# A mixture-of-experts feed-forward: the first weights fetched per batch by DMA, and the last normalisation moved to ScalarE

## What was changed

W1 and b1 are laid side by side in DRAM (128 rows of 258 numbers per expert, prepared with the inputs). SP reads the expert numbers into registers and fetches two experts' rows per batch straight into the slots, up to two groups ahead; the copies on ACT, the W1 table in SBUF and the turning of b1 are gone. The mixed b2 rows are spread per group, into two slots, by SP, in its order of work between the fetches and the stores. The last normalisation becomes: DVE forms minus mean times rstd (`off`), ACT applies scale and bias per batch (`norm`), DVE multiplies by gamma and adds the residual with beta in two instructions over the whole group (`outputs`). DVE writes the output of group n-3 in its step n, one group later than before.

```diff
-            sp.wait_ge(b2_mixed, 1)
-            sp.dma_start(mix_dram, b2mix[:, :]).then_inc(mix_out, 16)
-            sp.wait_ge(mix_out, 16)
-            for c, (g, e) in enumerate(MIX_LOTS):
-                sp.dma_start(B2M[:, g * GRP * P:e * GRP * P],
-                             mix_dram[g * GRP:e * GRP, :].rearrange("b d -> (b d)").partition_broadcast(P)
-                             ).then_inc(mix_in[c], 16)
-
             def store(n, q):
-                wait(sp, f_o, GRP * (n + 1))
+                wait(sp, f_o, n + 1)
                 sp.dma_start(out[bass.ds(n * GRP, GRP)].rearrange("b p f -> p b f"),
                              elu[:, q, :].rearrange("p (b f) -> p b f", f=P)).then_inc(stored[q], 16)
 
-            groups(sp, store, 0, GROUPS, 2, 0)
+            def spread_mix(n, q):
+
+                wait(sp, f_zb, n - 1)
+                sp.dma_start(B2M[:, q, :], mix_dram[bass.ds(n * GRP, GRP), :].rearrange("b d -> (b d)").partition_broadcast(P)
+                             ).then_inc(mix_in[q], 16)
+
+            def fetch(n, q):
+
+                for k in range(GRP):
+                    b = n * GRP + k
+                    if k % 2 == 0:
+                        chosen = experts(mybir.EngineType.SP, b * 2, 4)
+                    wait(sp, f_g, 4 * (b - 2 * GRP + 1))
+                    for j in range(2):
+                        sp.dma_start(w1s[:, q, k, j, :], w1b[bass.ds(chosen[2 * (k % 2) + j], 1)].rearrange("e p c -> p (e c)")
+                                     ).then_inc(w_in[q * GRP + k], 16)
+
+            def f_step(n, q):
+                if isinstance(n, int) and n == 0:
+                    sp.wait_ge(r_load, 1)
+                    sp.wait_ge(x_p, NB)
+                if due(n):
+                    fetch(n, q)
+                    if isinstance(n, int) and n == 0:
+                        sp.wait_ge(b2_mixed, 1)
+                        sp.dma_start(mix_dram, b2mix[:, :]).then_inc(mix_out, 16)
+                        sp.wait_ge(mix_out, 16)
+                    spread_mix(n, q)
+                if due(n - 4):
+                    store(n - 4, q)
+
+            groups(sp, f_step, 0, GROUPS, 4, 4)
...
-
-                    for c, (g, _) in enumerate(MIX_LOTS):
-                        if isinstance(n, int) and n == g:
-                            pool.wait_ge(mix_in[c], 16)
+                    wait(pool, mix_in[q], 8 * (n - q) + 16)
                     wait_apart(pool, f_z, 2 * (n + 1))
-                    nc.gpsimd.tensor_tensor(slot_a[:, q, :], slot_a[:, q, :], batches(B2M, n * GRP), ALU.add).then_inc(f_zb, 1)
-                    if isinstance(n, int) and n == MIX_LOTS[-1][0] - 1:
-                        pool.wait_ge(mix_in[-1], 16)
-
-                    wait_apart(pool, f_o, GRP * (n - 1))
-                    nc.gpsimd.tensor_tensor(as3(lre[:, q, :]), as3(batches(X, n * GRP)),
+                    nc.gpsimd.tensor_tensor(slot_a[:, q, :], slot_a[:, q, :], B2M[:, q, :], ALU.add).then_inc(f_zb, 1)
+                if due(n - 2):
+                    g, r = n - 2, 1 - q
+                    wait(pool, f_xn, GRP * (g - 1))
+                    wait_apart(pool, f_mv, GRP * (g + 1))
+                    inverse_std(g, q, f_rs)
+                    wait_apart(pool, f_o, g - 1)
+                    nc.gpsimd.tensor_tensor(as3(lre[:, q, :]), as3(batches(X, g * GRP)),
                                             betab[:, :].unsqueeze(1).to_broadcast([P, GRP, P]), ALU.add).then_inc(f_xb, 1)
-                if due(n - 1):
-                    wait_apart(pool, f_mv, GRP * n)
-                    inverse_std(n - 1, 1 - q, f_rs)
-
-            groups(pool, f_step, 0, GROUPS, 4, 1)
+
+            groups(pool, f_step, 0, GROUPS, 4, 2)
...
-                def scaled():
-
-                    wait_apart(dve, f_rs, 2 * g)
-                    for k in range(GRP):
-                        nc.vector.scalar_tensor_tensor(dif[:, q, k * P:k * P + P], slot_b[:, q, k * P:k * P + P],
-                                                       mv[:, q, 2 * k:2 * k + 1], gammab[:, :], ALU.subtract,
-                                                       ALU.mult).then_inc(f_y, 1)
-
-                def outputs():
-
-                    wait(dve, f_y, GRP * g)
-                    wait(dve, f_xb, g)
-                    if not isinstance(n, int) or g >= 3:
-                        dve.wait_ge(stored[q], g * 8 - 8 * (1 + q))
-                    for k in range(GRP):
-                        nc.vector.scalar_tensor_tensor(elu[:, q, k * P:k * P + P], dif[:, q, k * P:k * P + P],
-                                                       rstd[:, q, k:k + 1], lre[:, q, k * P:k * P + P], ALU.mult,
-                                                       ALU.add).then_inc(f_o, 1)
-
+                def off(go, ro):
+
+                    wait(dve, f_rs, 2 * (go + 1))
+                    nc.vector.scalar_tensor_tensor(off_mean[:, ro, :], mv[:, ro, 0:2 * GRP:2], -1.0, rstd[:, ro, :],
+                                                   ALU.mult, ALU.mult).then_inc(f_nb, 1)
+
+                def outputs(go, ro):
+
+                    wait(dve, f_xn, GRP * (go + 1))
+                    nc.vector.tensor_tensor(as3(dif[:, ro, :]), as3(dif[:, ro, :]),
+                                            wide_gamma.to_broadcast([P, GRP, P]), ALU.mult).then_inc(f_y, 1)
+                    wait(dve, f_y, go + 1)
+                    wait(dve, f_xb, go + 1)
+                    if not isinstance(n, int) or go >= 2:
+                        dve.wait_ge(stored[ro], go * 8 - 8 * ro)
+                    nc.vector.tensor_tensor(elu[:, ro, :], dif[:, ro, :], lre[:, ro, :], ALU.add).then_inc(f_o, 1)
+
+                if due(g - 1):
+                    off(g - 1, q)
                 if isinstance(n, int) and n == GROUPS:
-
+                    outputs(g - 2, r)
                     first(0)
                     second(0, 2)
                     measure(0, 2)
                     first(1)
                     second(2, GRP)
-                    scaled()
                     measure(2, GRP)
                     aggregate()
-                    outputs()
                 else:
                     if due(g):
+                        wait(dve, f_xn, GRP * (g - 1))
                         first(0)
                         first(1)
                         second(0, GRP)
-                    if due(g - 1):
-                        scaled()
+                    if due(g - 2):
+                        outputs(g - 2, r)
                     if due(g):
                         measure(0, GRP)
-                    if due(g - 1):
-                        outputs()
-                    if due(g):
                         aggregate()
 
-            groups(dve, f_step, 0, GROUPS, 4, 2)
+            groups(dve, f_step, 0, GROUPS, 4, 3)
...
-            act.wait_ge(b1_laid, 1)
-            act.wait_ge(r_load, 1)
-
-            def fetch(n, q, k):
-
-                for j, e in enumerate(experts(mybir.EngineType.Activation, (n * GRP + k) * 2, 2)):
-                    nc.scalar.activation(w1s[:, q, k, j, :], W1T[:, bass.ds(e * SLOTW, SLOTW)],
-                                         ACT.Identity).then_inc(f_w, 1)
-
-            for k in range(GRP):
-                fetch(0, 0, k)
+            def norm(g, q, k):
+
+                if k == 0:
+                    wait(act, f_nb, g + 1)
+                    wait(act, f_y, g - 1)
+                nc.scalar.activation(dif[:, q, k * P:k * P + P], slot_b[:, q, k * P:k * P + P], ACT.Identity,
+                                     bias=off_mean[:, q, k:k + 1], scale=rstd[:, q, k:k + 1]).then_inc(f_xn, 1)
 
             def f_step(n, q):
                 for k in range(GRP):
                     b = n * GRP + k
-                    wait(act, f_h, b + 1)
-                    wait(act, f_p, b - GRP + 1)
-                    if k == 0:
-                        wait(act, f_w, 2 * GRP * (n + 1))
-                        wait(act, f_g, 4 * GRP * n)
-                    for m in range(2 * FC):
-                        j, c = m // FC, m % FC
-                        nc.scalar.activation(hid(k)[:, m * P:m * P + P], PS[:, k, m * P:m * P + P],
-                                             ACT.Gelu, bias=w1s[:, q, k, j, FF + c:FF + c + 1]).then_inc(f_g, 1)
-                    if due(n + 1):
-                        fetch(n + 1, 1 - q, k)
-
-            groups(act, f_step, 0, GROUPS - 2, 4, 2)
+                    if due(n):
+                        wait(act, f_h, b + 1)
+                        wait(act, f_p, b - GRP + 1)
+                        if k == 0:
+                            wait(act, f_g, 4 * GRP * n)
+                        for m in range(2 * FC):
+                            j, c = m // FC, m % FC
+                            nc.scalar.activation(hid(k)[:, m * P:m * P + P], PS[:, k, m * P:m * P + P],
```

(70 more changed lines are left out.)

## The computation

```python
logits = jnp.mean(x, axis=1) @ Wr + br
routing_weights = jax.nn.softmax(logits, axis=-1)
...
top_w, top_i = jax.lax.top_k(rw_tok, K)          # K = 2, the same two for all tokens of a batch
top_w = jax.nn.softmax(top_w, axis=-1)
h = jax.nn.gelu(jnp.einsum('nd,edf->enf', xf, W1) + b1[:, None, :], approximate=False)
y = jnp.einsum('enf,efd->end', h, W2) + b2[:, None, :]
out = jnp.einsum('ne,end->nd', w_dense, y).reshape(B, S, D)
out = _layer_norm(out + x, gamma, beta)
...
x = x + _L0_ffn_ref(_layernorm(x, axis=-1), ...)
```

## Baseline

| | us |
|---|---|
| time, median of 3 runs (lowest, highest) | 365.93 (365.9, 367.87) |
| span of the profiled execution | 364.4 |
| PE busy (share of the span) | 296.8 (81%) |
| DVE busy | 294.5 (81%) |
| ACT busy | 247.2 (68%) |
| POOL busy | 217.3 (60%) |
| DMA traffic over the span | 22.48 MB, mean 62 GB/s |

### One profiled run, no edit

One profiled execution on the slowest core, in us unless ns is written; L12 is line 12 of the kernel. 1 busy time (PEld: TensorE's weight loads), 2 busy tenths in 40 slices (PEclk: granted clock), 3 DMA queues, 4 the chain that ended last, 5 costly groups with the idle time before them and its releaser, 6 DMA issues.

```text
span 364.4 us, 9318 instructions
## 1 busy us (share of the span) xinstructions
PE 296.8 (81%) x2146; PEld 240.0 (66%) x2147; DVE 294.5 (81%) x974; ACT 247.2 (68%) x746; POOL 217.3 (60%) x290
## 2 busy tenths in 40 slices
PE   0375879999999998899989743999999999999800
PEld 0364762312688776777767622999999999999800
DVE  6787749999679887888878974049999999999995
ACT  5388670000688788777887545799999999999400
POOL 7677541080726766567656850077777778777781
PEclk9999899999999999999999755799999999999965
DMA  7994420201010000000610000091111112011112
GB/s 221 290 426 102 53 49 3 43 2 43 0 41 6 1 3 0 0 0 0 208 39 0 1 0 3 27 405 63 32 33 29 29 29 57 29 29 29 32 54 58
DMA packets 22495, 22.48 MB, mean 62 GB/s; under 512 B 5983, under 2 KB 19895, under 8 KB 22071
## 3 DMA queue, kind: packets, MB, share of 16 engines
q1 hardware_dynamic: 22041, 21.83, 20.3%
q10 hardware_dynamic: 432, 0.39, 0.4%
HBM read 12.28 MB, written 4.82 MB: 47 GB/s over the span
## 4 chain that ended last, share of the span: by engine, by line
PE 56%; DVE 15%; issue 9%; ACT 8%; POOL 3%; DMA 2%; ACTq 1%; DVEq 1%; POOLq 1%; SPq 0%
PE PS L1082 17%; PE PS L1105 16%; PE PS L985 8%; PE PS L965 5%; ACT WH L875 3%; PE PS L966 3%; ACT prb L860 2%; DVE dif L619 2%; POOL rstd L340 2%; PE PS L1020 2%; DVE stats L514 2%; DVE slot_b L643 2%; PE PS L1026 2%; PE PS L1025 2%; DMA ROWS<-em_dram 2%
## 5 line engine op out<-in xcount | busy, mean ns | idle before, releaser
L985 PEld LDWEIGHTS PS<-WH,prb 128*128 128x128 f32 x512 | 65.9, 194 | 21.4 <-issue 12.9
L985 PE MATMUL PS<-WH,prb 128*128 (+1 forms) x512 | 66.4, 273 | 9.7 <-ACT prb L860 9.6
L1082 PE MATMUL PS<-WH,ROWS 128*128 (+1 forms) x512 | 70.4, 282 | 2.1 <-ACT ROWS L893 2.1
L1082 PEld LDWEIGHTS PS<-WH,ROWS 128*128 128x128 f32 x512 | 64.6, 198 | 2.6 <-issue 2.3
L619 DVE TENSOR_TENSOR dif<-lre,PS 128x512 f32<-128x512 f32 x64 | 43.7, 683 | 16.9 <-ACT lre L855 16.4
L855 ACT ACTIVATE lre<-PS 128x512 f32<-128x512 f32 x64 | 38.7, 605 | 24.9 <-PE PS L1020 22.2
L340 POOL TENSOR_TENSOR rstd<-rstd,neg_half 128x4 f32<-128x4 f32 x48 | 50.6, 1054 | 4.0
L893 ACT ACTIVATE ROWS<-LM 128x258 f32 x128 | 47.5, 434 | 0.9 <-issue 0.8
L754 DVE SCALAR_TENSOR_TENSOR dif<-slot_b,mv,gammab 128x128 f32<-128x128 f32 x64 | 40.3, 688 | 5.0 <-POOL rstd L340 5.0
L860 ACT ACTIVATE prb<-dif 128x512 f32<-128x512 f32 x64 | 40.8, 637 | 2.0 <-DVE dif L619 1.9
L571 DVE TENSOR_REDUCE mx<-PS 128x512 f32 (+1 forms) x64 | 38.4, 678 | 3.5 <-PE PS L966 3.5
(11 more groups left out here) (140 smaller groups left out, 591.5 us busy)
## 6 DMA issues: line engine op xcount, KB each, us to landing
out<-elu SPq DMA_DIRECT2D x16, 256.0 KB, 2.3
ROWS<-mix_dram SPq DMA_DIRECT2D x1, 3072.0 KB, 13.2
LX<-ROWS SPq DMA_DIRECT2D x1, 2048.0 KB, 15.9
LM<-ROWS SPq DMA_DIRECT2D x1, 2048.0 KB, 13.5
LM<-in_L_ffn_W SPq DMA_DIRECT2D x1, 1024.0 KB
ROWS<-in_L_ffn_W SPq DMA_DIRECT2D x2, 512.0 KB
ROWS<-mix_dram SPq DMA_DIRECT2D x2, 512.0 KB, 4.5
ROWS<-prb SPq DMA_DIRECT2D x1, 768.0 KB
```

What stands on the lines that cost most here:

```text
L985: last = nc.tensor.matmul(PS[:, bank, o:o + AVW], prb[:, k % 2, h * P:h * P + P], v, start=True, stop=True)
L1082: last = nc.tensor.matmul(PS[:, k, m * P:m * P + P], w1s[:, q, k, j, c * P:c * P + P], zt, start=True, stop=True)
```

## A guess before measuring

The prediction took PE to bound the feed-forward, with nothing gained in the middle. It summed +2.0 and +3.0 us at the start and -6.5 us at the end to -1.5 us, so 364.5 us, range 357.5 to 373.

## Measured

Run time went up by 8.4%.

The kernel with the change takes 397.78 us (397.65 to 398.31, 4 runs) against 366.9 us before: 1.084 times as long, 95% interval 1.080 to 1.087. The profiled execution spans 395.8 us against 364.4 us.

The account below looks back on a forecast made before the run.

Parts of the forecast that it names:

- only the two ends count: Feed-forward: PE is the bound, so less ACT and DVE work buys nothing in the middle; only start and end change the time.
- The strongest way to the other side: DVE step headed by POOL's reciprocal root: 0.5 us over PE's 7.15 us per group loses 7 us over 14 groups, about 371.
- the prediction's own sum: Whole kernel: +2.0 and +3.0 us at the start, -6.5 us at the end, together -1.5 us.
- The start: Feed-forward start: first product 2.0 us later, near 227.6; group 1's weights, behind SP's ordered work, cost another 3.0 us.
- The end: After PE's end: last statistics at 350.5 instead of 357.5, then 4.5 to 5 us instead of 4; gives back about 6.5.
- The premise that DVE trailed PE: Kernel's end: DVE is behind after PE's end, narrow instructions on its path; two wide ones per group keep it closer.

## Looking back

### Why the prediction was wrong

It forecast 364.5 us, with 357.5 to 373 as the range; the kernel takes 397.8 us.

**The step that failed: "only the two ends count".** Before, PE set the pace in the middle, and the prediction held that less work on ACT and DVE would leave that so; it put the middle at nothing. The trace after has 26.8 of its 31.4 us more there, between the first product of group 1 and PE's last product. The change takes work away but ties DVE's step to its own result through POOL: the offset (minus mean times reciprocal root) is DVE's first instruction of a step, it needs POOL's root of the group before, and POOL needs the statistics with which DVE's step before ends. Before, DVE asked for that root only behind both rounds of sums, and waited about 0.3 us for it. With SP's order out of the way the chain takes 8.54 us per group, longer than PE's 7.15 us, and it is the main cause: with the offset moved behind the sums (and DVE's wait for ACT with it) the kernel took 381.6 us instead of 397.8 us, and with the b2 rows spread ahead of SP's fetches as well 372.7 us, with PE full again between 250 and 350 us.

**The strongest way to the other side was named, and mis-sized.** The prediction said that this loop might exceed 7.15 us by 0.5 us and end at 371 us. It exceeds it by 1.4 us; with that the prediction's own sum gives 384 us. A likely reason is that DVE's instructions are longer beside POOL's: the 128x4 offset takes 1.22 us on average in the kernel after and 0.15 us where POOL is idle, and the wide addition 1.24 us in the middle and 0.69 us in the tail. That is 1.6 us; a step without it would take about 6.9 us, an estimate from these figures. One instruction of POOL in the kernel after, then DVE at the same moment:

```profile
345.45 1.27 POOL L482 TENSOR_TENSOR lre<-X,betab 128x512 f32<-128x512 f32 x1
```

```profile
345.51 1.23 DVE L762 SCALAR_TENSOR_TENSOR off_mean<-mv,rstd 128x4 f32<-128x4 f32 x1 [3.27 <-POOL rstd L358]
```

Both end at 346.7 us. The offset and POOL's addition both start when the same root is done, so they collide: each offset of the kernel after takes 1.22 or 1.23 us. With the offset moved behind the outputs, one fell where POOL was idle:

```profile
307.61 0.15 DVE L762 SCALAR_TENSOR_TENSOR off_mean<-mv,rstd 128x4 f32<-128x4 f32 x1
```

The Trainium skill, "SBUF — State Buffer", section "SBUF: two separate sides", says that a VectorE instruction with two SBUF inputs and a GpSimd instruction that reads SBUF exclude each other for the whole instruction, whichever starts first. The rows above agree: POOL's addition starts 0.06 us before the offset, and the offset ends 0.02 us after it. No run took the collision away by itself, so its share of the 1.4 us is argued and not shown.

**The loop through SP was overlooked.** The prediction followed SP's order at the start (fetch, b2 rows, next fetch) but not in the middle. There the spread of a group's b2 rows stands behind eight fetches (4.6 us to issue), which stand behind a store, which waits for DVE's outputs, which wait for POOL's root, which stands behind the addition of b2 rows two groups earlier. It makes groups 9.28 us long on average (six roots in a row) instead of 8.54. With the spread issued ahead of the fetches alone the kernel took 389.1 us, 8.7 us less than the change.

**The start was right in kind and 1.5 us short.** The first product came 2.0 us later, as forecast. The first product of group 1 came 6.5 us later, not 5.0. The prediction counted 3.0 us of waiting for its W1; PE waited 1.5 us. The other 3.0 us are slower products ahead of it, 2.4 of them in the last three rows of eight products, which took 2.1, 1.9 and 1.65 us where they had taken 1.2, 1.06 and 1.06, at a granted clock of 0.83 over 235 to 250 us where it had been 1.00. PE had idled 3.84 us ahead of its first product instead of 2.09.

**The end gave back 1.9 us, not 6.5.** The premise that DVE trailed PE holds: before the change its groups came 7.6 us apart, against PE's 7.15. The prediction put the last statistics 5.6 us after PE's end, where they had come 12.6 us after it; they came 9.1 us after it. They no longer stand behind narrow instructions, but behind POOL's root, the offset and the outputs of the groups before: the chain of the middle runs through the tail too. From there to the last results it took 5.9 us, where 4.5 to 5 was forecast and 4.0 the time before. Even with both waits moved the end gives back only 3.6 us.

**W1 by DMA is not the main cause, though PE waits for it.** PE's idle time before its W1 products ends with a landing of W1 (20.4 us in all, 15.1 of them between 250 and 375 us), but a fetch lands 2.2 us after its issue (the median of 128); it is issued late, behind a store for which SP waited 32.0 us in that stretch until DVE had written the outputs. With the old normalisation and the same fetches and spread the kernel took 373.6 us, 6 us above before.

What stays open: the 5 us (1.4%) that are left when both waits are moved were not taken apart by a run. The trace of that kernel has its first product of group 1 at 243.6 us, 7.9 us later than before, then 2.0 us more up to PE's end, and 3.6 us less behind it. Nor did a run move the stores alone out of the way of the fetches.

### What to carry to other kernels

When an engine with slack is given work, look at where in its step the new instruction waits and on what: a result that another engine makes from the end of the step before does not belong at the head of the next one, because then the step's whole length plus the other engine's latency is the shortest possible period, whatever the busy shares say. An engine that issues several kinds of transfers in order couples all that they wait for; put first what releases others, and what waits for a late result last. A wait for a DMA in the trace says only that the transfer was late; follow the issuing engine back before blaming the transfer.

### What was unexpected of the hardware

A 128x4 instruction on VectorE took 0.15 us where GpSimd was idle, and up to 1.23 us beside a GpSimd instruction. SyncE took 4.6 us to issue eight fetches of 129 KB, 0.58 us each with the loads of the expert numbers in between, while a fetch landed in about 2.2 us. So the spread behind them lost more time to its place in the order (4.6 us) than to its own way to landing (3.4 us).
